# A top-16 select on VectorE in three column parts, in a kernel that gathers on GpSimd at the same time

### What does this kernel compute?

```python
# product-key memory: 8 heads, 8 rows of 128 x 128 tables for each head and token
s, idx = jax.lax.top_k(sub_scores, K)
...
w_down = w_down_embed[indices]; w_up = w_up_embed[indices]      # gathers
x = gelu(einsum('nd,nhkd->nhk', q_tok, w_down))
out = einsum('nhk,nhkd->nd', x * softmax(best_s), w_up)

# attention over the 16 best keys, 8 heads
logit = einsum('bmd,bld->bml', q * scale, k)
_, idx = lax.top_k(logit, 16)
aw = softmax(einsum('bmd,bmkd->bmk', q * scale, k[idx]))
out = einsum('bmk,bmkd->bmd', aw, v[idx])
```

### Which lines change?

The select's one instruction over 746 columns is replaced by three over 250, 250 and 246, with a yield ahead of the second and of the third. The last part gives the signal to TensorE. The items that run alone do not use this function.

```diff
+THIRDS = ((0, 250), (250, 500), (500, T_REAL))
...
                 dve.sem_inc(top_self, -1)
                 dve.wait_ge(e_ready, 1)
                 dve.sem_inc(e_ready, -1)
-                dve.scalar_tensor_tensor(p_n, w_n, NEG, p_n, ALU.is_equal, ALU.mult).then_inc(p_ready, 1)
+                for j, (begin, end) in enumerate(THIRDS):
+                    if j:
+                        yield
+                    ins = dve.scalar_tensor_tensor(p_n[:, begin:end], w_n[:, begin:end], NEG, p_n[:, begin:end],
+                                                   ALU.is_equal, ALU.mult)
+                ins.then_inc(p_ready, 1)
```

### What did one profiled run look like?

The page is one execution under the profiler, slowest core; times in us unless marked ns, Lnnn a source line. Parts: engine busy times, 40 slices in busy tenths (PEclk is TensorE's granted clock), DMA queues, the critical chain, the costliest instruction groups (busy, mean ns, idle before and its releaser), DMA issues. The chain is left out here.

```text
span 3033.9 us, 45032 instructions
## 1 busy us (share of the span) xinstructions
PE 2343.1 (77%) x11680; PEld 1602.0 (53%) x11680; DVE 2103.2 (69%) x8078; ACT 1532.2 (51%) x3268; POOL 1860.9 (61%) x1780
## 2 busy tenths in 40 slices
PE   5677787787867677786777677877776688889999
PEld 3445555565645455564565455655555466644444
DVE  3444535444568877787888878788876678867776
ACT  2334535445545544554554544554444466666665
POOL 0253546456767777777777777777777023346776
PEclk7788988797977788778877888878878889999999
DMA  3122223223323333333333333333333010000000
GB/s 67 32 82 56 82 65 87 62 74 93 96 84 103 100 99 102 100 99 100 100 99 100 100 100 101 102 98 99 100 99 101 2 59 3 1 1 4 7 4 7
DMA packets 91891, 217.82 MB, mean 72 GB/s; under 512 B 37665, under 2 KB 40892, under 8 KB 91398
## 3 DMA queue, kind: packets, MB, share of 16 engines
q0 software_dynamic: 73728, 201.42, 23.2%
q1 hardware_dynamic: 17503, 13.49, 1.8%
q10 hardware_dynamic: 422, 0.16, 0.0%
HBM read 210.35 MB, written 1.53 MB: 70 GB/s over the span
## 5 line engine op out<-in xcount | busy, mean ns | idle before, releaser
L1642 POOL DMA_INDIRECT arena<-in_tables,idx x1536 | 1543.8, 1005 | 805.3 <-issue 452.3
L479 PE MATMUL psum<-att,v_b 125*17 125x125 f32 x3392 | 528.3, 311 | 50.6 <-PEq L475 50.6
L464 PE MATMUL psum<-ident,att 125*125 125x125 f32 x1696 | 325.1, 328 | 281.4 <-PEq L458 280.6
L464 PEld LDWEIGHTS psum<-ident,att 125*125 125x125 f32 x1696 | 280.7, 231 | 371.4 <-issue 359.0
L938 ACT ACTIVATE arena<-arena,vals 125x128 f32<-125x128 f32 x1536 | 465.7, 391 | 10.6 <-ACTq L934 6.5
L479 PEld LDWEIGHTS psum<-att,v_b 125*17 125x17 f32 x3392 | 343.7, 110 | 170.0 <-issue 78.1
L1364 DVE CUSTOM_DVE_ANT_0 arena<-arena,xn 125x128 f32<-125x128 f32 x1536 | 340.8, 286 | 84.4 <-DMA arena<-in_tables,idx 81.0
L596 PE MATMUL psum<-arena,ident 125*125 125x128 f32 (+1 forms) x2624 | 385.9, 307 | 4.3 <-PEq L593 4.2
L596 PEld LDWEIGHTS psum<-arena,ident 125*125 125x125 f32 x2624 | 348.9, 199 | 45.6 <-issue 28.2
L832 ACT ACTIVATE att<-att,negmax 125x746 f32<-125x746 f32 x144 | 131.8, 915 | 468.5 <-ACTq L831 465.0
L449 PE MATMUL psum<-QK,q_slot 128*125 128x512 f32 x384 | 250.5, 739 | 138.7 <-PEq L447 138.7
(11 more groups left out here) (170 smaller groups left out, 3270.1 us busy)
## 6 DMA issues: line engine op xcount, KB each, us to landing
arena<-in_tables,idx POOLq DMA_INDIRECT x1536
q_slot<-QK SPq DMA_DIRECT2D x384, 7.8 KB
arena<-in_W SPq DMA_DIRECT2D x2, 2048.0 KB, 10.2
arena<-in_x SPq DMA_DIRECT2D x5, 186.5 KB
stage<-in_mask SPq DMA_DIRECT2D x1, 793.5 KB
pkwq<-in_pkwq SPq DMA_DIRECT2D x1, 512.0 KB, 13.2
pkkeys<-in_pkkeys SPq DMA_DIRECT2D x1, 512.0 KB, 13.6
out<-h_tok SPq DMA_DIRECT2D x2, 250.0 KB
```

The lines of the kernel that those rows point to most:

```text
L464: ins = pe.transpose(dst, pr[n % 3][:, ROWS * c:ROWS * (c + 1)], ident[0:ROWS, 0:ROWS])
L479: ins = pe.matmul(bank[BANK_O][row:row + VW, column:column + ROWS], v_b[:, par, h, c, :], pt[n % 2][:, ROWS * c:ROWS * (c + 1)], start=(c ...
L1642: pool.indirect_dma_start(out=G[:, c, r, :], out_offset=None, in_=t["tables"], in_offset=bass.IndirectOffsetOnAxis(ap=idx[p][:, k:k + 1], ...
```

### How long did it take before?

| | |
|---|---|
| median of 3 runs | 3035.96 us (3032.63 to 3040.48) |
| the profiled execution | 3035.7 us, span 3033.9 us |
| granted TensorE clock, mean | 0.848 |
| TensorE busy | 2343.1 us, 77% |
| VectorE busy | 2103.2 us, 69% |
| GpSimd busy | 1860.9 us, 61% |
| ScalarE busy | 1532.2 us, 51% |
| GpSimd, gathers: busy; idle before them | 1543.8 us; 805.3 us, of which 452.3 us "issue" |

### What happened to the run time?

The edit saved 0.93% of the run time.

| | before | after |
|---|---|---|
| median | 3034.51 us (4 runs) | 3005.74 us (3005.11 to 3013.05, 4 runs) |
| ratio after to before | | 0.9907, 95% interval 0.9886 to 0.9928 |
| the profiled execution | 3035.7 us, span 3033.9 us | 3005.55 us, span 3003.7 us |
| VectorE busy | 2103.2 us | 2116.4 us |
| last gather ends at | 2349.6 us | 2318.5 us |

The kernel is 28.8 us faster. VectorE has 13 us more to do, so the time did not come from its work. The last gather ends 31.1 us earlier, and the span is 30.2 us shorter: all of the gain is made before the last gather ends, and what follows is as long as it was.

The account below looks back on a forecast made before the run. The prediction took GpSimd's gathers to set the pace. Gains of 1.0 us a tile, less returned collisions and 0.6 us of longer holds, net 0.1, 2 us over 17 tiles; possible open seams made it 3: 3033 us, range 3016 to 3047.

Parts of the forecast that it names:

- GpSimd sets the pace and VectorE's own time is nearly free: Between 1200 and 2300 us: gathers and their issue fill 1087 of 1100 us; VectorE waits 45.7 us for their data.
- Two-input instructions hold the gathers: VectorE instructions with two SBUF inputs keep GpSimd out: a gather takes 0.94 us, but 1.58 when starting inside a select.
- The hold reaches across the seam between adjacent instructions: Back-to-back two-input VectorE instructions hold a gather throughout: 2.65 us when starting in two multiplications with the select right behind.
- six of eight steps: Steps of a tile with both generators run out: parts back to back, holds 0.16 us longer, 0.6 us a tile lost.
- Should the seams let a gather in, another 20 us would go: Case of open seams between instructions: another 20 us gained; its chance moved the forecast gain from 2 to 3 us.
- The two steps of a tile with other work between the parts: Pair ranking and one-hot rows: holds shrink from 0.6 to about 0.1 and 1.7 to about 1.2 us, 1.0 us a tile.
- Moved collisions: In pair ranking and the one-hot rows, collisions that move elsewhere return a third of the 1.0 us a tile gained.
- The fixed cost of two more instructions: On VectorE, a start costs about 0.08 us, so two more make a back-to-back hold 0.16 us longer.
- The later signal to TensorE costs nothing: At the select's end: signalling TensorE later is free, since TensorE waits first for the next item's scores_read.
- faster by over 0.3%: Outcome for the whole kernel, given chance 0.35, beside 0.44 for within 0.3% and 0.21 for slower.

### Why the prediction missed

**The main cause.** GpSimd's indirect gathers set the pace, and VectorE's select, which reads two SBUF inputs, kept a gather out that started inside it: 87 such holds cost 42.8 us. In three parts, 75 holds cost 7.4 us, since the gather gets in when the part in which it started is through, even where the next part follows with nothing between. That made the kernel 28.8 us faster (ratio 0.9907); with the three parts issued in a row, no other work between them in any item, it took 3007.48 us against 3037.99 (ratio 0.9896).

**GpSimd sets the pace and VectorE's own time is nearly free: right.** VectorE got 13 us busier and the kernel 28.8 us faster. With a one-input max of the same length in the select's place VectorE was as busy as before (2101.2 us), and the kernel took 2991.53 us against 3037.99.

**Two-input instructions hold the gathers: right.** The Trainium skill, "SBUF — State Buffer", section "Who interferes with whom", says the same of instructions in general: a VectorE instruction with two SBUF inputs contends with a GpSimd instruction that reads SBUF, one with a single input outside the fast modes does not. The traces agree: a gather starting in the select took 1.58 us, one starting in a max 0.95, and of 136 gathers starting well inside a one-input `match_replace` that writes as many columns as the select none was held by more than 0.02 us.

**The hold reaches across the seam between adjacent instructions: this step failed.** The forecast read it from one kind of place, two one-hot multiplications with the select behind them, where a gather took 2.65 us, and carried it over to the seams between the parts. From it followed that in six of eight steps the parts would hold 0.16 us longer than the whole, 0.6 us a tile lost. That the parts lie back to back there was right (112 of 144 items); what they do to a gather was not. In truth the selects with no multiplications ahead of them bring nearly all, 35.4 of the 37.9 us of holds that went: such a hold fell from 0.49 to 0.10 us on average, and all 62 gathers of the changed kernel that waited at a seam from one part to the next got in there. The kernel before had no case of two selects or parts in a row, but it had seams that let a gather in, which the forecast overlooked. All five gathers caught in the pair addition (`tensor_tensor`, two SBUF inputs) with the select right behind were let in at the seam between them. One of them starts 0.15 us into the addition and takes 0.41 us more, so that it is in when the select begins:

```profile
1378.28 1.35 POOL L1642 DMA_INDIRECT arena<-in_tables,idx  x1 [0.30 <-issue]
```

```profile
1378.13 0.69 DVE L1274 TENSOR_TENSOR pair_s<-s 125x512 f32<-125x512 f32 x1
1378.73 0.93 DVE L1175 SCALAR_TENSOR_TENSOR att<-att 125x746 f32<-125x746 f32 x1
```

"Should the seams let a gather in, another 20 us would go" was the right term, but it moved the forecast by 1 us of 20, a weight of some 5%, and it was sized too small.

**The two steps of a tile with other work between the parts: about right.** For a gather caught in the one-hot multiplications with the select behind, the forecast was from 1.7 to 1.2 us; measured were ten holds of 1.19 and six of 0.54. Moved collisions were to return a third of 1.0 us a tile, some 6 us in all; they returned 8.6. The second part with the index arithmetic behind it now holds fifteen gathers for 0.34 us each, and in the step of pair ranking, where a hold was to shrink to 0.1 us, the first part, the softmax's subtraction and the second part together hold five for 0.63 us each.

**The fixed cost of two more instructions: right in size, cheap.** Forecast were 0.16 us for two, measured 0.14: from the start of three parts in a row to the next instruction 0.99 us pass (1723.74 to 1724.73), from that of the whole select 0.85. The sum behind the 0.08 us a start doesn't come out, though: steps of 0.85 us for 746 columns and 0.60 for 512 leave about 0.05. The cost lands on VectorE's slack. That slack is not endless: with the parts in a row and an addition of 64 columns between each two of them, the kernel gave back 12.7 of the 30.5 us (3020.16 against 3007.48) at the same gather time (1505.9 us busy against 1506.8).

**The later signal to TensorE costs nothing: nothing contradicts it.** It wasn't measured by itself. With the select whole but issued two pieces of other work later in every item the kernel was 12.8 us faster, so no large cost hides there.

**The range** ended at 3016 us, above the 3005.74 measured. The one case named for a clear gain, the seams letting a gather in, comes by the forecast's own terms (2 and 20 us) to about 3014 us, outside that range. A chance of 0.35 for faster by over 0.3%, 9 us, doesn't fit a weight of 5% for the only case that would bring it.

### What carries over to other kernels?

Where GpSimd's indirect gathers set the pace, look at their single durations, not at VectorE's busy share: see in which VectorE instruction each long one starts. Here nearly all of the time lost this way lay in instructions with two SBUF inputs. Cutting a long two-input instruction into parts shortened the wait even with nothing between the parts, at 0.07 us of VectorE for each cut, and moving it away from two other two-input instructions brought 12.8 us by itself. When a rule on what happens between two instructions is read from one place of a trace, give the opposite an even chance until a second, different place shows it, and look for that place in the trace at hand: here the pair addition had it.

### What did the runs show of the hardware?

- The select holds a gather only if the gather starts inside it, and not even then if it starts in the first few hundredths of a microsecond. In the kernel before, GpSimd:

```profile
1739.08 0.95 POOL L1642 DMA_INDIRECT arena<-in_tables,idx  x1 [0.30 <-issue]
...
1746.60 0.95 POOL L1642 DMA_INDIRECT arena<-in_tables,idx  x1 [0.30 <-POOLq L1639]
1747.85 1.44 POOL L1642 DMA_INDIRECT arena<-in_tables,idx  x1 [0.30 <-issue]
```

  and VectorE:

```profile
1739.07 0.98 DVE L1175 SCALAR_TENSOR_TENSOR att<-att 125x746 f32<-125x746 f32 x1 [0.26 <-DVEq L1174]
...
1746.36 0.92 DVE L1169 MATCH_REPLACE8 att<-m,att 125x746 f32<-125x746 f32 x1
1747.53 0.94 DVE L1175 SCALAR_TENSOR_TENSOR att<-att 125x746 f32<-125x746 f32 x1 [0.26 <-DVEq L1174]
```

  The first gather starts 0.01 us behind the select's start and passes. The second starts 0.24 us into a `match_replace`, which has one input of 746 columns, and passes too. The third starts 0.32 us into the select and takes 0.49 us more; it is let in 0.81 us after the select's start, though the select's record is 0.94 us long. So a hold is about as long as what is left of 0.81 us, and 0.29 us for a part of 250 columns. Where one of the two inputs lay in PSUM there was no hold: in the kernel before 4 gathers start inside the 0.61 us of `stage<-psum,cols,stage` and 13 inside the 0.29 us of `h_tok<-h_tok,psum`, and none took over 0.95 us. Holds on instructions with one input were few, 0.23 us at most, most of them on `tensor_scalar` or a copy.
- The same seam can be open or closed. With the three parts in a row they step 0.33 us apart in either case; all 58 gathers that were caught in a part and waited at the seam to the next were let in, and with one caught in the one-hot multiplications all 32 seams stayed closed. Neither the kind of the next instruction nor the spacing tells them apart. With an addition in each seam 51 gathers were let in beside an addition and one was not, and of 16 caught in the multiplications ten were held to the end of the third part while six, which started 0.05 us later, were let in between the two multiplications. Nor is it the multiplications alone: in the changed kernel the seam from a part to the index arithmetic was closed in 15 of 15 cases, and with the parts in a row the seam between the two comparisons that make the one-hot rows was open five times and closed twice. The Trainium skill, "SBUF — State Buffer", section "SBUF: two separate sides", calls the shared port pair an exclusive lock, held for a whole instruction; the 58 agree with a lock that is given up at each instruction's end, the 32 do not. What keeps it over a seam stays open.
